# Layer 1 of a two-layer conv/attention kernel: the 5x5 depthwise convolution of two K units computed by VectorE instead of TensorE, in a new order of units

**Trace summary.** One profiled execution on the slowest core, in us unless ns is written; L12 is line 12 of the kernel. 1 busy time (PEld: TensorE's weight loads), 2 busy tenths in 40 slices (PEclk: granted clock), 3 DMA queues, 4 the chain that ended last, 5 costly groups with the idle time before them and its releaser, 6 DMA issues. The chain is left out here.

```text
span 3861.5 us, 72992 instructions
## 1 busy us (share of the span) xinstructions
PE 3420.9 (89%) x29584; PEld 2056.8 (53%) x29584; DVE 2084.5 (54%) x2899; ACT 1600.8 (41%) x1584; POOL 1298.8 (34%) x1040
## 2 busy tenths in 40 slices
PE   6999967888888888889699999999999999969991
PEld 3444424444444444445367766776667667744440
DVE  5666657787877878887222543255324633441114
ACT  4232316766666766677122332233223322311114
POOL 3010117888887878889100011001001100000001
PEclk9999978999999999999899999999999999989995
DMA  5333231112222121221687677668766786432337
GB/s 198 130 146 125 98 137 56 46 60 90 70 87 94 45 106 56 96 76 45 217 304 245 254 253 257 244 237 272 272 219 227 274 283 218 156 109 92 104 120 315
DMA packets 200300, 621.08 MB, mean 161 GB/s; under 512 B 22517, under 2 KB 78453, under 8 KB 172329
## 3 DMA queue, kind: packets, MB, share of 16 engines
q1 hardware_dynamic: 172032, 517.51, 38.6%
q0 software_dynamic: 27584, 98.57, 6.7%
q10 hardware_dynamic: 360, 0.37, 0.0%
HBM read 446.14 MB, written 169.86 MB: 160 GB/s over the span
## 5 line engine op out<-in xcount | busy, mean ns | idle before, releaser
L587 POOL TENSOR_TENSOR exp_lo<-exp 128x1024 bf16<-128x1024 f32 x512 | 1015.0, 2010 | 217.4 <-ACT exp L843 216.8
L898 DVE TENSOR_REDUCE max_parts<-ps_s 128x1 f32<-128x512 f32 x1024 | 655.2, 682 | 203.0 <-PE ps_s L678 195.9
L843 ACT ACTIVATE exp<-ps_x,score_scale 128x1024 f32<-128x1024 f32 x512 | 558.7, 1108 | 133.1 <-PE ps_x L700 124.8
L1253 PE MATMUL ps_x<-x_pair,w_qkv_high 128*128 128x512 f16 x1536 | 460.8, 382 | 32.6 <-DMA x_pair<-x_low 29.6
L678 PE MATMUL ps_s<-k_int,q_int 128*128 128x512 bf16 x1024 | 357.7, 400 | 82.0 <-DVE max_parts L898 51.6
L1284 PE MATMUL ps_x<-rows_of_x,tap_band 64*64 64x256 f32 x7680 | 427.4, 380 | 0.9 <-issue 0.9
L1476 DVE STREAM_TRANSPOSE conv<-conv_of_x 128x1024 f32<-128x1024 f32 x96 | 185.0, 1928 | 399.4 <-ACT conv_of_x L1410 397.4
L700 PE MATMUL ps_x<-q_int,k_int 128*128 128x512 bf16 x1024 | 321.7, 397 | 79.4 <-ACT x_high_stage L818 38.9
L1464 DVE STREAM_TRANSPOSE rows_of_x<-qkv 128x1024 f32<-128x1024 f32 x96 | 190.3, 1982 | 357.4 <-ACT qkv L1368 243.7
L1284 PEld LDWEIGHTS ps_x<-rows_of_x,tap_band 64*64 64x64 f32 x7680 | 318.0, 133 | 107.0 <-issue 4.7
L716 PE MATMUL ps_o<-v_int,exp 128*128 128x65 bf16 x4096 | 329.0, 196 | 40.8 <-DVE o_t L929 35.9
(11 more groups left out here) (156 smaller groups left out, 5274.3 us busy)
## 6 DMA issues: line engine op xcount, KB each, us to landing
x_pair<-x_high SPq DMA_DIRECT2D x96, 1024.0 KB, 5.1
x_pair<-x_low SPq DMA_DIRECT2D x96, 1024.0 KB, 8.1
tap_band<-tap_table_scr SPq DMA_DIRECT2D x384, 170.0 KB, 3.5
qk_scr<-qkv_stage SPq DMA_DIRECT2D x64, 512.0 KB, 2.6
k_relu_t_scr<-k_relu_t POOLq DMA_DIRECT2D x64, 512.0 KB, 7.3
k_relu_t_back<-k_relu_t_scr SPq DMA_DIRECT2D x64, 512.0 KB, 7.7
v_scr<-qkv_stage SPq DMA_DIRECT2D x32, 512.0 KB, 2.6
q_pair<-qk_scr SPq DMA_DIRECT2D x32, 512.0 KB, 4.6
```

The lines of the kernel that those rows point to most:

```text
L587: nc.gpsimd.tensor_tensor(ex_lo[j][:], ex[j][:], ex[j][:].bitcast(BF16)[:, 1::2], ALU.subtract).then_inc(lo_made, 1)
L843: nc.scalar.activation(ex[j][:], flat(xslot(b, key, first)[:]), ACT.Exp, scale=keep["score_scale"][:]).then_inc(x_evac, 1)
L898: nc.vector.tensor_reduce(part[h % 2][:, u // 2, u % 2:u % 2 + 1], ps_s[u % 2][:], AX.X, ALU.max).then_inc(s_max, 1)
L1253: last = nc.tensor.matmul(slot(key)[:, half, :], wt[u % 2][:, t, :], xt[m % 2][:, t, half * HALF:(half + 1) * HALF], start=(t == 0 and i = ...
```

**Old kernel.**

- median of 3 runs: 3861.43 us
- the profiled execution's own time: 3863.29 us
- its span in the profile: 3861.5 us
- TensorE (PE) busy: 3420.9 us (89%)
- VectorE (DVE) busy: 2084.5 us (54%)
- ScalarE (ACT) busy: 1600.8 us (41%)
- GpSimd (POOL) busy: 1298.8 us (34%)
- granted TensorE clock, mean: 0.959
- DMA, mean over the span: 161 GB/s
- K stores, issue to landing, median (x64): 7.3 us

**Task.**

```python
qkv = jnp.einsum('oc,bchw->bohw', w_qkv, x)                       # 1536 x 512
y = lax.conv_general_dilated(qkv, w_dw, window_strides=(1, 1), padding=[(2, 2), (2, 2)],
                             feature_group_count=3 * INNER)       # 5 x 5, depthwise
agg = jnp.einsum('gok,bgkhw->bgohw', w_pw, y as 192 groups of 8)  # pointwise in groups of 8
qkv_ms = jnp.concatenate([qkv, agg], axis=1)                      # 128 heads of q, k, v (8 each)
q, k = relu(q), relu(k)
vk = jnp.einsum('bhdn,bhen->bhde', [v, 1], k)
out = jnp.einsum('bhde,bhen->bhdn', vk, q)
out = out[:, :, :-1] / (out[:, :, -1:] + 1e-15)
out = batch_norm(jnp.einsum('oc,bchw->bohw', w_proj, out)) + x
```

**Change tried.** The convolution of two units, K of j = 2 and K of j = 3 (units 6 and 9), leaves TensorE. They are put first in the order; ScalarE stores their QKV rows to HBM, GpSimd's queue loads them image by image, VectorE does one memset and 25 multiply-adds over shifted windows for each of the 16 images, spread by a table over the steps and convolution chunks of positions 1 to 9, GpSimd's queue stores the result, and SyncE's loads it for the pointwise work at positions 8 and 10. The K and attention stores move from GpSimd's queue to ScalarE's; K has one staging buffer instead of two, and the pointwise weights are built unit by unit in two buffers instead of all at the start. `bn_part` moves to the last stage to make room.

```diff
+    ORDER = [3 * j + kind for j, kind in ((2, K), (3, K), (0, K), (0, V), (0, Q), (1, K), (1, V), (1, Q), (2, V), (2, Q), (3, V), (3, Q))]
+    POOLED = [6, 9]
+    BANDED = [u for u in ORDER if u not in POOLED]
+    place = {u: p for p, u in enumerate(ORDER)}
+    point_at = {u: place[u] + 1 for u in BANDED}
+    point_at.update({6: 8, 9: 10})
...
+        gin = [sb(f"pool_in{i}", [P, N]) for i in range(2)]
+        acc = sb("pool_acc", [P, N])
...
-        kT = [sb(f"k_relu_t{i}", [P, NB, P]) for i in range(2)]
+        kT = sb("k_relu_t", [P, NB, P])
...
+        MACS = (TAPS + 1) * B * len(POOLED)
+        macs_in = {}
+        left = MACS
+        for p in range(1, 10):
+            for s in range(B + 2, B + 2 + CHUNKS):
+                macs_in[p, s] = (4 if s % 4 == 1 else 3) if p < UN and ORDER[p] in BANDED else 0
+                left -= macs_in[p, s]
+        steps = [(p, s) for p in range(1, 10) for s in range(B + 2)]
+        for n, slot_of in enumerate(steps):
+            macs_in[slot_of] = left * (n + 1) // len(steps) - left * n // len(steps)
```

GpSimd's queue:

```diff
-                def store_k(half, j, b):
-                    n = 16 * j + 8 * half + b
-                    pool.wait_ge(act_evac, act_no[("point", 3 * j, b) if half else ("turn", 3 * j, b)] + 1)
-                    pool.dma_start(io["k_scr"][half, j, b], kT[n % 2][:].rearrange("p i c -> p (i c)")).then_inc(k_stored[n % 2], 16)
...
+                def load(i):
+
+                    g, b = i // B, i % B
+                    pool.wait_ge(raw_out[b % 2], 16 * (4 * g + b // 2 + 1))
+                    if i >= 2:
+                        pool.wait_ge(pool_out[i % 2], 16 * (i // 2))
+                    pool.dma_start(gin[i % 2][:], io["pool_in"][g, b]).then_inc(pool_in[i % 2], 16)
+
+                def store(i):
+
+                    pool.wait_ge(summed, i + 1)
+                    pool.dma_start(io["pool_out"][i // B, i % B], gin[i % 2][:]).then_inc(pool_out[i % 2], 16)
```

ScalarE, at the end of a QKV eviction, and for K:

```diff
+                    if u in POOLED:
+                        act.wait_ge(act_evac, act_no[key] + 1)
+                        act.dma_start(io["pool_in"][POOLED.index(u), b], raw[b % 2][:]).then_inc(raw_out[b % 2], 16)
+
+                def store_k(key):
+                    n = k_no[key]
+                    act.wait_ge(act_evac, act_no[key] + 1)
+                    dst = io["k_scr"][int(key[0] == "point"), key[1] // 3, key[2]]
+                    act.dma_start(dst, kT[:].rearrange("p i c -> p (i c)")).then_inc(k_stored, 16)
...
                 def to_k(key, n):
 
                     act.wait_ge(x_ready, ring[key] + 1)
-                    if n >= 2:
-                        act.wait_ge(k_stored[n % 2], 16 * (n // 2))
-                    nc.scalar.activation(kT[n % 2][:].rearrange("p i c -> p (i c)"), flat(slot(key)[:]), ACT.Relu).then_inc(act_evac, 1)
+                    if n >= 1:
+                        act.wait_ge(k_stored, 16 * n)
+                    nc.scalar.activation(kT[:].rearrange("p i c -> p (i c)"), flat(slot(key)[:]), ACT.Relu).then_inc(act_evac, 1)
```

VectorE (`macs` issues the multiply-adds that the table gives to a step, one after each other piece of work and the rest at the step's end):

```diff
+                def mac(step_no):
+
+                    i, n = step_no // (TAPS + 1), step_no % (TAPS + 1)
+                    g = i // B
+                    if n == 0:
+                        if i == 0:
+                            dve.wait_ge(dw_in, 16)
+                        else:
+                            dve.wait_ge(summed, i)
+                        ch.done(nc.vector.memset(acc[:], 0.0))
+                        return
+                    if n == 1:
+                        dve.wait_ge(pool_in[i % 2], 16 * (i // 2 + 1))
+                    t = TAPS // 2 if n == TAPS else (n - 1 if n <= TAPS // 2 else n)
+                    dy, dx = t // 5 - 2, t % 5 - 2
+                    y0, y1, x0, x1 = max(0, -dy), SIDE - max(0, dy), max(0, -dx), SIDE - max(0, dx)
+                    src = pixels(gin[i % 2][:])[:, y0 + dy:y1 + dy, x0 + dx:x1 + dx]
+                    part = pixels(acc[:])[:, y0:y1, x0:x1]
+                    ch.wait()
+                    last = nc.vector.scalar_tensor_tensor(src if n == TAPS else part, src, dw[:, g, t:t + 1], part,
+                                                          ALU.mult, ALU.add)
+                    if n == TAPS:
+                        last.then_inc(summed, 1)
+                    else:
+                        ch.done(last)
```

More of the change, by code:

```diff
@@ L1053, in linear_attention @@
         kv_masked = sem("d_kv_masked")
-        k_stored = [sem(f"d_k_stored{i}") for i in range(2)]
+        k_stored = sem("d_k_stored")
+        raw_out = [sem(f"d_raw_out{i}") for i in range(2)]
+        pool_in = [sem(f"d_pool_in{i}") for i in range(2)]
+        summed = sem("d_summed")
+        edges_ready = sem("d_edges_ready")
+        pool_out = [sem(f"d_pool_out{i}") for i in range(2)]
+        pool_back = sem("d_pool_back")
+        dw_in = sem("d_dw_in")
         k_back = [sem(f"d_k_back{i}") for i in range(2)]
@@ L1057, in linear_attention, with step @@
         chain = sem("d_chain")
[L1059 to L1063, removed]
+        def step(p, b):
+            u = ORDER[p] if p < UN else None
+            j, kind = (u // 3, u % 3) if p < UN else (None, None)
+            done = ORDER[p - 1] if p > 0 and ORDER[p - 1] % 3 == Q else None
+            seq = [("qkv", u, b)] if p < UN and b < B else []
+            if kind in (K, V) and 0 < b <= B:
@@ L1064, in step @@
                 seq.append(("turn", u, b - 1))
-            if u < UN and kind == V and b > 1:
+            if kind == V and b > 1:
                 seq.append(("prod", 0, j, b - 2))
-            if u < UN and kind == Q and 0 < b <= B:
+            if kind == Q and 0 < b <= B:
                 seq.append(("out", 0, j, b - 1))
-            if u > 0 and b < B:
-                seq.append(("point", u - 1, b))
-            if u > 0 and kind == Q and 0 < b <= B:
+            for v in ORDER:
+                if point_at[v] == p and b < B:
+                    seq.append(("point", v, b))
@@ L1072, in step @@
+            if kind == Q and 0 < b <= B:
                 seq.append(("prod", 1, j, b - 1))
-            if u > 0 and kind == K and 0 < b <= B:
-                seq.append(("out", 1, j - 1, b - 1))
-            if u < UN and kind == Q and b > 1:
+            if done is not None and 0 < b <= B:
+                seq.append(("out", 1, done // 3, b - 1))
+            if kind == Q and b > 1:
                 seq.append(("back", 0, j, b - 2))
-            if u > 0 and kind == K and b > 1:
-                seq.append(("back", 1, j - 1, b - 2))
@@ L1079, in step @@
-            return [k for k in seq if not (k[0] == "turn" and k[2] >= B)]
+            if done is not None and b > 1:
+                seq.append(("back", 1, done // 3, b - 2))
+            return seq
         def stages():
-            for u in range(UN + 1):
+            for p in range(UN + 1):
                 for b in range(B + 2):
-                    yield from step(u, b)
-                if u < UN:
+                    yield from step(p, b)
+                if p < UN and ORDER[p] in BANDED:
@@ L1102, in linear_attention @@
                 act_no[key] = len(act_no)
+            if key[0] in ("turn", "point") and key[1] % 3 == K:
+                k_no[key] = len(k_no)
             if key[0] == "out":
@@ L1107, in linear_attention, with cv_of @@
         slot = lambda key: ps_x[ring[key] % RING]
+        points = [key for key in held if key[0] == "point"]
+        blocks_of = list(dict.fromkeys(key[1] for key in points))
+        slots = [(p, s) for p in range(UN + 1) for s in range(B + 2 + CHUNKS)]
+        MACS = (TAPS + 1) * B * len(POOLED)
[8 more added lines that the diff above has]
+            macs_in[slot_of] = left * (n + 1) // len(steps) - left * n // len(steps)
+        mac_from, total = {}, 0
+        for n, key in enumerate(slots):
+            mac_from[n] = total
+            total += macs_in.get(key, 0)
+        mac_from[len(slots)] = total
+        assert total == MACS
+        store_in, load_in = {}, {}
+        for i in range(B * len(POOLED)):
+            store_in[i] = next(n for n in range(len(slots)) if mac_from[n] >= (TAPS + 1) * (i + 1))
+            load_in[i + 2] = store_in[i] + 2
+            if i + 2 < B * len(POOLED):
+                assert mac_from[load_in[i + 2] + 1] <= (TAPS + 1) * (i + 2)
+        shared = {u for u in ORDER if sum(point_at[u] == point_at[v] for v in ORDER) > 1}
+        def cv_of(u, b):
+            return int(u in POOLED) if u in shared else b % 2
+        cv_former, cv_user = {}, {}
+        for key in points:
+            cv_former[key] = cv_user.get(cv_of(*key[1:]))
+            cv_user[cv_of(*key[1:])] = key
         out_keys, back_keys = list(out_no), list(back_no)
@@ L1147, in _, with transfers @@
+                def transfers(p, s):
+                    n = slots.index((p, s))
+                    for i in range(B * len(POOLED)):
+                        if load_in.get(i) == n:
+                            load(i)
```

(151 more changed lines are left out.)

118 lines of the change are left out of this document (68 added, 50 removed).

**Forecast.** It took TensorE to bound layer 1, with DMA bounding the first two units after reordering. Sum: 3861 - 71 (convolutions) + 45 (first steps) + 5 (K buffer, issues) = 3840 us, range 3806 to 3872.

**Effect.** Slower: a run takes 4.2% more time than it did.

The changed kernel took 4022.9 us, median of 4 runs (4016.26 to 4026.95), against 3859.0 us for the kernel before in the same comparison. The ratio is 1.0417, with a 95% interval of 1.0391 to 1.0444: 164 us slower. The profiled execution took 4026.95 us, its span is 4025.2 us.

A forecast was written before the change was run, and what follows sets the result against it.

The forecast's parts named there:

- TensorE loses two convolutions, 71 us: Layer 1: two of twelve unit convolutions leave TensorE, 35.6 us each, 71 us together, all on the path.
- The multiply-adds take some 500 us on VectorE: Layer 1: 16 images of 26 VectorE instructions, estimated at 1.15 to 1.3 us each, add some 500 us.
- about 1,100 was forecast: VectorE's busy time in layer 1 would be near 1,100 of 1,500 us.
- They fit beside TensorE with little lag: Multiply-adds just fit: 33 us beside 35.6 us of TensorE convolution, about 3 us per step against 2.6 us free.
- The first steps are bound by DMA and lose about 45 us: Sixteen steps of the two units now first, limited by DMA traffic, lose 2.8 us each, 45 us.
- the single K buffer and the issues 5: K's store must land before the next eviction; with issues on ScalarE's queue this costs some 5 us.
- 8.85 was forecast: Each step of the two units now first moves 3.15 MB at 356 GB/s, taking 8.85 us.
- The way back of the result: Loading the finished convolution for the pointwise work: the prediction's sum gave it no term and no size.
- The strongest way to a slower kernel that I named: Multiply-adds at 1.6 us take 42 us beside each 35.6 us convolution, some 100 us more, ending near 3940 us.

**Why the prediction was wrong.**

The main cause of the slowdown is one load in SyncE's list. In the steps where TensorE does the pointwise work of the two moved units, the finished convolution (0.5 MB) is loaded from HBM only after the loads of x and of K of the same step. The K load waits for the K-V products, and those come right before the pointwise matmuls in TensorE's own list. So TensorE waited 8.0 us on average in each of 16 steps, 128.0 us together, and its granted clock fell to 0.82 and 0.81 there. With that load alone moved ahead of the x and K loads, the kernel took 3870.3 us instead of 4022.9.

The steps of the prediction, one by one:

- **TensorE loses two convolutions, 71 us.** Right: the convolution went from 427.4 to 355.7 us, 71.7 us less.
- **The multiply-adds take some 500 us on VectorE.** Right: 384 at 1193 ns, 16 at 1275 ns and 16 memsets at 912 ns, 493 us together. VectorE was busy 1056 us in layer 1; about 1,100 was forecast.
- **They fit beside TensorE with little lag.** This step failed in part. I compared VectorE's busy time in a step with the step's length, and even so 3 us of multiply-adds were to go into 2.6 us free. With the load issued early, leaving out 23 of the 25 taps made the kernel 31.9 us faster. In the steps of Q units, about half of that, the cost is latency: a multiply-add stood ahead of the division that frees a PSUM slot for the next QKV matmuls, and the steps took 13.1 us instead of 12.0, with VectorE busy only 42.61 of 53 us.
- **The first steps are bound by DMA and lose about 45 us, the single K buffer and the issues 5.** Right in size. Positions 0 to 2 took 248.2 us; the old first unit took 103.3 us and sixteen steps at 6.05 us would be 96.8, which leaves 48 us. The DMA engines were 97 and 98% busy at 373 and 378 GB/s there, and the steps of position 1 took 8.4 us on average where 8.85 was forecast. The 5 us for the K buffer are not shown: two buffers in these units changed the time by 4.4 us, within overlapping intervals. The Trainium skill, HBM Reference, section "Specifications (TRN2)", gives about 358 GB/s as a core's share and about 425 GB/s for a core streaming alone; the 373 to 382 GB/s of one core here lie between.
- **The way back of the result: the step that failed.** The sum had no term for it. I counted what the DMA engines would move and what each engine would compute, but not when the new load would be issued and how long TensorE would stand before it lands. Positions 8 and 10 took 236.3 and 234.4 us with the late load and 157.0 and 158.0 us with the early one: 156 us. The strongest way to a slower kernel that I named, multiply-adds of 1.6 us, did not happen.

Put together: -72 for the convolutions, +48 in the first three units, +44 in positions 3 to 7 and 9 (the sum of the table's differences there is 43.6), -12 at the start and the end, and +156 for the late load give 164 us; the medians differ by 163.9. Of the 44 us the taps account for about 32. Of the other 12, 5.5 are one wait at the end of position 6: the last K-V products waited 4.9 us for the K load and then took 4.2 us, against 1.4 and 2.2 in the kernel before. That wait stayed, at 5.1 to 6.2 us, in all four kernels run later, also with most taps left out; which part of the change delays the load is open.

Of the 156 us, 118.6 are the wait itself (128.0 us, of which 9.4 remain with the early load). The rest is in the main the clock: in one such step TensorE waited 7.1 us, and after it the 16 pointwise matmuls took 3.75 us and the four of the Q unit beside them 2.84 us, against 1.95 and 1.88 us with the early load, 2.8 us more. That the clock follows from the wait is shown by the same run: with the early load it was 1.00 at position 8 and 0.98 at position 10.

**What to carry to other kernels.**

For each new load ask not only how much it moves but what stands ahead of it in the list of the engine that issues it: if a wait there is released by the consumer's own work just before it needs the data, the whole time to landing is exposed in every step (6.6 us here), even where the DMA engines are busy for only 44% of the stage. The sign in a profile is that TensorE and the DMA engines work in turn: here they were busy for 0 and 90% of the wait, and for 100 and 8% of the 6 us after it. The trace then shows the issue beginning where the consumer's previous work ends. Filler work on an engine with spare time must also not stand ahead of the instruction that frees a buffer for the bottleneck: one multiply-add of 1.1 us there cost 1.1 us in each step of the Q units.

**What the runs showed of the hardware.**

TensorE's clock fell within short periodic waits: with about 7 us of idling in each 24 us step the granted clock was 0.82 over position 8 and 0.81 over position 10. In the step looked at it was 1.00 before the wait (3 us), 0.50, the lower of its two levels (1.2 GHz), in the last 4 us of the wait and still in the 3.7 us of solid work after it, and 1.00 (2.4 GHz) again from 6.3 us after the end of the wait. The same 128x128 float32 matmuls took 421 ns there (median) and 275 ns with the early load, their weight loads 333 and 192 ns. In the first two units, where TensorE waited for x, the granted clock was 0.90 and 0.92.

How long a transfer takes to land depended on what moved beside it: the K store of 0.5 MB took 2.6 us (median) at position 8 with the late load, where it went out after the other transfers had landed, and 6.9 us with the early load, where the DMA engines moved 289 GB/s instead of 173.
